# Attention score blocks: alternating long and short query tiles, and a fill between the two heads' scores

## The diff under test

The tiles of a pair come in the order 0, 7, 6, 1, 2, 5, 4, 3, and the products with the values are made for the groups (0, 7), (1, 6), (2, 5) and (3, 4), half a group in each block. A block on TensorE is now: the first head's transposes (of two blocks earlier), the first head's scores, the fill or projection, the second head's scores, the second head's transposes, and half of a group's products. Tiles 0 to 3 have both heads transposed in one burst and copied by one instruction. The fills of q and k are copied out of PSUM by ScalarE into a new buffer `wide`, and GpSimd makes the high and low parts from that, where ScalarE made the high and VectorE the low part from PSUM. The copies of the heads' outputs move from VectorE to ScalarE. There are six buffers of probabilities in place of eight and three of their transposes in place of two. The buffers of the FFN's inputs move with them, and both halves of a pair's projection come in the next pair.

```diff
-P_SLOTS = 8
-LAG_T = 4
+P_SLOTS = 6
-UNITS = {0: ("q", 0), 1: ("q", 1), 2: ("k", 0), 3: ("k", 1),
-         4: ("project", 1), 5: ("v", 0), 6: ("v", 1), 7: ("project", 0)}
+ORDER = (0, 7, 6, 1, 2, 5, 4, 3)
+GROUPS = [tuple(sorted(ORDER[2 * g:2 * g + 2])) for g in range(4)]
+PLACES = [(0, 3), (1, 2), (0, 3), (1, 2)]
+UNITS = (("q", 0), ("q", 1), ("project", 0), ("k", 0), ("k", 1), ("project", 1), ("v", 0), ("v", 1))
...
+        def tile_of(block):
+            return ORDER[block % BLOCKS]
+
+        def bursts(block):
+
+            return [(0, 1)] if tile_of(block) < 4 else [(0,), (1,)]
+
+        def bursts_before(block):
+            return block // BLOCKS * 12 + sum(len(bursts(k)) for k in range(block % BLOCKS))
...
+        def products(g):
+
+            short, long = GROUPS[g]
+            rest = [(j, 1, False, False) for j in range(short + 1, long + 1)]
+            if short == 0:
+                return [(0, 0, True, True), (0, 1, True, False)] + rest[:-1] + [(long, 1, False, True)]
+            return [(0, None, True, False)] + rest + [(j, None, False, j == short) for j in range(1, short + 1)]
+
+        def middle(g):
+
+            columns = [2 if tile is None else 1 for _, tile, _, _ in products(g)]
+            return min(k for k in range(len(columns)) if 2 * sum(columns[:k]) >= sum(columns))
...
+            def split(m, what, c):
+                i = PARTS.index((what, c))
+                high, rest = (q_high, q_low) if what == "q" else (k_high, k_low)
+                pool.wait_ge(wide_ready, (m - 1) * 4 + i + 1)
+                nc.gpsimd.tensor_scalar(high[m % 2][:, half(c)], wide[i % 2][:], 1.0, 1.0,
+                                        ALU.mult, ALU.mult).then_inc(high_ready, 1)
+                pool.wait_ge(high_ready, m * 4 + i + 1)
+                nc.gpsimd.tensor_tensor(rest[m % 2][:, half(c)], wide[i % 2][:],
+                                        high[m % 2][:, half(c)].bitcast(F32), ALU.subtract).then_inc(low_ready, 1)
...
+                for e in range(BLOCKS):
+                    for h in range(2):
+                        scale(n * BLOCKS + e, h)
+                    if UNITS[e][0] in "qk" and n + 1 < PAIRS:
+                        split(n + 1, *UNITS[e])
...
+            def take_T(block, k):
+            def take_wide(m, what, c):
+                i = PARTS.index((what, c))
+                sc.wait_ge(filled, m * 4 + i + 1)
+                at_least(sc, low_ready, m * 4 + i - 1)
+                nc.scalar.activation(wide[i % 2][:], m_ps[:], ACT.Copy,
+                                     scale=QSCALE if what == "q" else 1.0).then_inc(wide_ready, 1)
+
+            def take_heads(n, c):
+                sc.wait_ge(pv_done, n * 4 + 2 * (c + 1))
+                at_least(sc, projected, (n - 1) * 2 + c + 1)
+                nc.scalar.copy(heads[:, half(c)], o_ps[:]).then_inc(o_taken, 1)
...
-                        exps(*divmod(n * STEPS + 2 * e - 1, STEPS))
-                    for u in late_steps(n, e):
-                        take_T(u)
-                    exps(n, 2 * e)
+                    block = n * BLOCKS + e
+                    if block > 0:
+                        exps(block - 1, 1)
+                    if e == 4 and n > 0:
+                        take_heads(n - 1, 1)
+                    if e == 0 and n > 0:
+                        take_heads(n - 1, 0)
+                    if block >= 2 and len(bursts(block - 2)) > 1:
+                        take_T(block - 2, 0)
                     take_unit(n, e)
-                    if new_batch(n) and e in (4, 5):
+                    exps(block, 0)
+                    if block >= 2:
+                        take_T(block - 2, len(bursts(block - 2)) - 1)
...
-            def finish_unit(n, e):
-                what, c = UNITS[e]
-                if what in "qk" and n + 1 < PAIRS:
-                    low(n + 1, what, c, m_ps[:])
-                if (what, c) == ("project", 1) and n > 0:
-                    add(n - 1, 1)
-                if (what, c) == ("project", 0):
-                    add(n, 0)
-
-                    if e == 4 and n > 0:
-                        take_heads(n - 1, 1)
-                    if e == 7:
-                        take_heads(n, 0)
...
-                    before_this = n * BLOCKS + e - 1
-                    if before_this >= 0:
-                        denominators(*divmod(before_this, TB))
-                    row_max(n, 2 * e)
-                    if before_this >= 0:
-                        invert(*divmod(before_this, TB))
-                    mask(n, 2 * e)
-                    row_max(n, 2 * e + 1)
-                    mask(n, 2 * e + 1)
-                    finish_unit(n, e)
+                    row_max(block, 0)
+                    if block > 0:
+                        denominators(block - 1)
+                    mask(block, 0)
+                    if block > 0:
+                        invert(block - 1)
+                    if UNITS[e][0] == "project" and n > 0:
+                        add(n - 1, UNITS[e][1])
+                    row_max(block, 1)
+                    mask(block, 1)
...
+            def transposes(block, k):
+                pe.wait_ge(scaled, 2 * block + bursts(block)[k][-1] + 1)
+                at_least(pe, t_taken, bursts_before(block) + k)
+                place = 0
+                for j in range(tile_of(block) + 1):
+                    for h in bursts(block)[k]:
+                        for r in range(2):
+
+                            rows = slice(r * DH, (r + 1) * DH)
+                            last = nc.tensor.transpose(turned[:, r, place * DH:(place + 1) * DH],
+                                                       probs[(2 * block + h) % P_SLOTS][rows, tile_cols(j)],
+                                                       ident[rows, rows])
+                        place += 1
                 last.then_inc(t_ready, 1)
...
+            def values(group, second):
+                n, g = divmod(group, 4)
+                (short, _), (a, b) = GROUPS[g], PLACES[g]
+                every, some = products(g), (slice(middle(g), None) if second else slice(0, middle(g)))
+                buf = probsT[group % 3]
+                if not second:
+                    pe.wait_ge(t_taken, bursts_before(2 * group + 2))
+                for j, tile, start, stop in every[some]:
+                    if tile is None:
+                        rows, places = slice(j, j + short + 2, short + 1), slice(a, b + 1, b - a)
+                    elif tile == 0:
+                        rows, places = slice(j, j + 1), slice(a, a + 1)
+                    else:
+                        rows, places = slice(short + 1 + j, short + 2 + j), slice(b, b + 1)
                     for h in range(2):
-                        ins = nc.tensor.matmul(
-                            o_ps[h * DH:(h + 1) * DH, queries], v[n % 2][:, j, h * DH:(h + 1) * DH],
-                            probsT[two % 2][h][:, j, cols], start=start, stop=stop)
-                if end == len(blocks):
-                    ins.then_inc(pv_done, 1)
+                        last = nc.tensor.matmul(
+                            o_ps[h * DH:(h + 1) * DH, :].rearrange("p (t q) -> p t q", q=P)[:, places, :],
+                            v[n % 2][:, j, h * DH:(h + 1) * DH], buf[:, rows, h, :], start=start, stop=stop)
+                if second:
+                    last.then_inc(pv_done, 1)
...
-                        at_least(pe, added, 2 * n - 1)
+                fills = n + 1 < PAIRS
+                if what in "qk" and fills:
+
+                    if (what, c) == ("q", 0):
+                        pe.wait_ge(v_taken, n * 2 + 2)
+                    elif (what, c) == ("k", 0):
+                        if n > 0:
+                            pe.wait_ge(added, (n - 1) * 2 + 1)
+                        else:
+                            pe.wait_ge(xT_ready, 6)
                     else:
-                        pe.wait_ge(low_ready, (n + 1) * 4 + i)
+                        pe.wait_ge(wide_ready, n * 4 + PARTS.index((what, c)))
                     fill(n + 1, what, c)
...
-                    late = late_steps(n, e)
-                    for u in late[:1]:
-                        transposes(u)
-                    scores_of(n, 2 * e)
-                    scores_of(n, 2 * e + 1)
-                    for u in late[1:]:
-                        transposes(u)
+                    block = n * BLOCKS + e
+                    if block >= 2 and len(bursts(block - 2)) > 1:
+                        transposes(block - 2, 0)
+                    scores_of(block, 0)
                     unit(n, e)
-                    for back, two, first, end in (VALUES if n else VALUES_FIRST)[e]:
-                        if n >= back:
-                            values(n - back, two, first, end)
-            last_steps = (*late_steps(PAIRS, 0), *late_steps(PAIRS, 1))
-            transposes(last_steps[0])
-            values(PAIRS - 1, 2, 0, 6)
```

(167 more changed lines are left out.)

99 lines of the change are left out of this document (35 added, 64 removed).

## What the kernel has to compute

```python
h = layernorm(x)                                  # over the last axis, eps 1e-5
q, k, v = split_heads(h @ Wq, h @ Wkv)            # 16 heads of 64
s = (q * 64 ** -0.5) @ k.T                        # 1024 x 1024 for each head
p = where(j > i, 0, exp(s - max(s, all columns))) # causal; the max is not masked
o = (p @ v) / (sum(p) + 1e-8)
x = x + merge_heads(o) @ Wo + bo
x = x + ffn(layernorm(x))                         # 8 experts, 4 of them picked, and a shared one
```

## Where the time went without the edit

| what | before |
|---|---|
| time, median of three runs | 1356.72 us |
| profiled execution: time, span | 1356.77 us, 1354.9 us |
| TensorE matmul busy | 1282.8 us (95%) |
| TensorE weight load busy | 912.2 us (67%) |
| VectorE busy | 1100.6 us (81%) |
| ScalarE busy | 867.2 us (64%) |
| GpSimd busy | 443.5 us (33%) |
| chain that ended last | PE 64%, DVE 23%, ACT 6%, issue 5% |

### Its profile

How to read it: one execution, slowest core, us unless ns; L and a number is a source line. 1 busy time by engine, 2 the same in 40 slices (tenths; PEclk the granted TensorE clock), 3 DMA queues, 4 the chain that set the end, 5 groups by cost and what they waited for, 6 DMA issues and landing times.

```text
span 1354.9 us, 32723 instructions
## 1 busy us (share of the span) xinstructions
PE 1282.8 (95%) x12636; PEld 912.2 (67%) x12636; DVE 1100.6 (81%) x2265; ACT 867.2 (64%) x1907; POOL 443.5 (33%) x576
## 2 busy tenths in 40 slices
PE   4899999999999999999999999999999999969898
PEld 2566666666666666666666666666666666648787
DVE  5888888878888888888888888788888888968886
ACT  3666666776676767766666666767676676634443
POOL 3423232333333333333333333333333332322322
PEclk8999999999999999999999999999999999989999
DMA  6122222212111122222222222121112222000000
GB/s 183 48 48 48 48 48 48 48 40 48 40 33 34 46 48 48 48 48 48 49 48 48 48 48 48 40 48 36 32 38 48 48 48 64 2 1 8 17 15 24
DMA packets 34325, 59.65 MB, mean 44 GB/s; under 512 B 7104, under 2 KB 17408, under 8 KB 34176
## 3 DMA queue, kind: packets, MB, share of 16 engines
q1 hardware_dynamic: 29952, 55.50, 17.1%
q10 hardware_dynamic: 4224, 2.10, 0.5%
HBM read 5.15 MB, written 2.10 MB: 5 GB/s over the span
## 4 chain that ended last, share of the span: by engine, by line
PE 64%; DVE 23%; ACT 6%; issue 5%; POOL 1%; DMA 1%; SPq 0%; ACTq 0%; DVEq 0%; POOLq 0%
PE s_ps L901 22%; PE o_ps L927 15%; DVE neg_max L643 12%; PE turned L912 10%; PE m_ps L876 5%; ACT probs L460 4%; PE m_ps L868 3%; DVE s_ps L649 3%; PE m_ps L870 2%; PE m_ps L869 2%; PE turned L1067 2%; DVE k_low L618 1%; DVE heads L662 1%; ACT probsT L470 1%; PE turned L1057 1%
## 5 line engine op out<-in xcount | busy, mean ns | idle before, releaser
L643 DVE TENSOR_REDUCE neg_max<-s_ps 128x1 f32<-128x1024 f32 x512 | 623.9, 1219 | 74.0 <-PE s_ps L901 73.9
L380 POOL TENSOR_SCALAR probs<-probs,rden 128x640 f32<-128x640 f32 (+7 forms) x512 | 375.2, 745 | 766.6 <-DVE rden L658 766.6
L470 ACT COPY probsT<-turned 128x640 f32<-128x640 f32 (+7 forms) x512 | 327.1, 639 | 285.7 <-PE turned L912 281.8
L460 ACT ACTIVATE probs<-s_ps,neg_max 128x640 f32<-128x640 f32 (+7 forms) x512 | 381.3, 746 | 83.0 <-DVE s_ps L649 82.2
L927 PE MATMUL o_ps<-probsT,v 128*64 128x256 f32 (+1 forms) x2688 | 299.8, 359 | 2.0 <-ACT probsT L470 1.9
L912 PEld LDWEIGHTS turned<-ident,probs 64*128 64x128 f32 x4608 | 196.5, 138 | 129.7 <-issue 72.8
L901 PE MATMUL s_ps<-k_high,q_high 64*128 64x512 f32 x512 | 236.9, 463 | 16.9 <-ACT probs L460 9.8
L912 PE MATMUL turned<-ident,probs 64*128 64x64 f32 x4608 | 242.2, 228 | 9.1 <-POOL probs L380 3.5
L901 PE MATMUL s_ps<-k_high_swap,q_high_swap 64*128 64x512 f32 x512 | 237.7, 464 | 10.9 <-ACT probs L460 9.3
L927 PEld LDWEIGHTS o_ps<-probsT,v 128*64 128x64 f32 x2688 | 165.3, 137 | 105.4 <-issue 45.3
L901 PE MATMUL s_ps<-k_low,q_high 64*128 64x512 f32 x512 | 201.6, 394 | 0.0
(11 more groups left out here) (135 smaller groups left out, 1577.5 us busy)
## 6 DMA issues: line engine op xcount, KB each, us to landing
q_high_swap<-q_high SPq DMA_DIRECT2D x64, 256.0 KB, 3.5
q_low_swap<-q_low SPq DMA_DIRECT2D x64, 256.0 KB, 4.7
k_high_swap<-k_high SPq DMA_DIRECT2D x64, 128.0 KB, 2.9
k_low_swap<-k_low SPq DMA_DIRECT2D x64, 128.0 KB, 3.0
stream<-in_L_attn_x SPq DMA_DIRECT2D x4, 512.0 KB, 5.9
out<-wqk ACTq DMA_DIRECT2D x8, 256.0 KB, 2.3
wo<-in_L_attn_Wo SPq DMA_DIRECT2D x1, 512.0 KB, 6.8
wqk<-in_L_attn_Wq SPq DMA_DIRECT2D x1, 448.0 KB, 6.5
```

The lines of the kernel that those rows point to most:

```text
L380: nc.gpsimd.tensor_scalar(pr[:, 0:(t + 1) * P], pr[:, 0:(t + 1) * P], rden[:, s:s + 1], 1.0, ALU.mult, ALU.mult).then_inc(scaled, 1)
L460: nc.scalar.activation(probs[s % P_SLOTS][:, 0:(t + 1) * P], s_ps[s % 2][:, 0:(t + 1) * P], ACT.Exp, bias=neg_max[:, s:s + 1], accum_out=e ...
L470: nc.scalar.copy(buf[:, 0:t + 1, tile_cols(t % 2)].rearrange("p j (r q) -> p r j q", r=2), turned[:, :, 0:(t + 1) * DH].rearrange("p r (j ...
L643: nc.vector.tensor_reduce(neg_max[:, s:s + 1], s_ps[s % 2][:], AX.X, ALU.max, negate=True)\
```

## A guess before measuring

TensorE, busy 95% of the span, was taken to bound the long attention stage. Waits removed, 1.1 to 1.4 us a pair, less 0.4 to 0.5 added, net 0.8, about 25 us: 1332 us, 8 in 10 between 1308 and 1352.

## Timing with the edit

Slower: a run takes 0.82% more time than it did.

The kernel takes 1369.17 us (median of four runs, 1368.03 to 1371.28), the kernel before beside it 1358.3 us: ratio 1.0082, 95% interval 1.0058 to 1.0105, so it is slower by 0.8%. The forecast was 1332 us.

The account below looks back on a forecast made before the run.

Parts of the forecast that it names:

- the size of TensorE's added work: On TensorE in the attention stage: dearer score starts and one more group of products cost 0.4 to 0.5 us a pair, 13 to 16 us.
- a dearer start of the scores: On TensorE: scores that follow other work pay about 0.08 us, with one more such change in each of four long blocks.
- The waits: TensorE's waits in the attention stage, mainly between two heads' scores: removing them saves 1.1 to 1.4 us a pair, 35 to 45 us.
- The strongest way to the other side: ScalarE's in-order queue, with added copies, delays next scores 0.3 us a block beyond waits saved: about 1375 us; slower overall 0.15.
- Narrower products: On TensorE: products keep as many columns in more, narrower instructions; one more group of them is within the 0.4 to 0.5 us a pair.

## Review

### Why the prediction was wrong

- **Main cause: parting the two heads' scores cost TensorE more work than the waits it removed in the steady pairs were worth.** In a pair of heads the waits fell by 1.50 us (1.89 to 0.39), and the work rose by 1.64 us (34.15 to 35.79), 1.65 of it in the scores: they take 0.89 + 0.80 us a block around a fill, and 1.48 side by side. With the fill put between the scores in the kernel before, alone, they take 0.88 + 0.80 as well. Of these 0.21 us a block some 0.04 to 0.08 come with any other work between the scores (with transposes there, a stretch of 1.82 to 1.86 us took 1.90), and 0.12 to 0.14 with a trip of TensorE from work on 64 rows of its array to work on 128 and back. With four such trips a pair taken out of the changed kernel again by another order of the same pieces, the kernel took 1356.0 us, 0.31% below the kernel before (interval 0.9957 to 0.9981), where the changed kernel is 0.82% above it: that order is worth 15 us, more than the whole loss of 11.
- **The step that failed is the size of TensorE's added work.** The prediction put it at 0.4 to 0.5 us a pair: a dearer start of the scores, 0.08 us in each of four long blocks, and one more group of products. It is 1.64. The start was read rightly, but the second one is added in all eight blocks; and the exit, from scores to a fill, about 0.1 us, was not counted, though the kernel before shows the like in its transposes: a burst of 16 takes 0.61 us ahead of a fill and 0.52 ahead of scores. The 1.2 us a pair left out of the sum are some 38 us in 32 pairs, about the distance between the 1332 us forecast and the 1369 measured; that the two agree so well is luck, since the waits removed beyond the estimate (some 8 us) and the loss at the ends (below) about cancel.
- **The waits were forecast rightly, if a little low.** 1.1 to 1.4 us a pair was the estimate, 1.50 the outcome, and TensorE's share of the chain that ended last rose from 64% to 85%. Putting the scores side by side in the changed kernel cost 46 us (1415.3 us): the distance between them is needed there, and it is the 128-row work chosen to fill it that costs.
- **The strongest way to the other side was the wrong one, and its sum does not come out.** It was to be ScalarE, holding back the next scores with its longer queue, by 0.3 us in every block, to about 1375 us. The weight loads' waits for its exponentials fell from 71.0 to 19.5 us in all. And 0.3 us in 256 blocks are 77 us, which would have led far past 1400.
- **Narrower products were rightly counted as nearly free.** Their work without waits went from 8.84 to 9.03 us a pair, about the start of one more piece (eight a pair for seven). The 0.39 us of waits in their row are not theirs alone: the larger part is the transposes behind them waiting for ScalarE's copy.
- **Not forecast: the ends.** Some 6.9 us of the 11.6 us of span lie outside the steady pairs: 4.2 in the first pair, where TensorE is idle 7.2 us of the first 33 (5.5 before) at a granted clock of 0.84 (0.88 before), 1.7 ahead of the FFN and 1.3 in it. TensorE stood at the lower of its two levels, 1.2 in place of 2.4 GHz, for 47.7 us of the profiled span and for 35.1 in the kernel before, all of it outside the 30 pairs in between; ahead of the FFN, where TensorE is busy 15.2 of 26.2 us (15.0 of 24.6 before), the granted clock was 0.74 (0.88 before). By an estimate, 12.6 us more at half the clock are at most 6.3 us, nearly all that the ends lost. Whether the clock is the cause there or only follows the idle time no run shows. The profile of the kernel with the four trips taken out loses more still at the ends, 11.6 us with 58.7 us at the lower level, and gains 10.2 in its 30 steady pairs, 35.69 us in the mean for the 36.03 of the kernel before.

### What to carry to other kernels

When work is moved between two runs of matmuls to cover a wait, count TensorE's changes of kind in every block, in both directions: here a fill between two scores cost 0.21 us each time, 54 us in 256 blocks, against 48 us of waits removed. Keep pieces that use the array in the same way together and part the waiting pieces by as few trips as possible; then check what single buffer the new neighbours share: with one trip in every block the transposes had to wait for a copy of 1.02 us out of the one buffer they share, and the kernel took 1383.7 us. An order that pays on one engine must be put into the other engines' queues too: with the fill moved on TensorE alone the kernel before took 11% longer.

### What the runs showed of the hardware

A change between 64-row and 128-row work shows as late starts and not as idle time: the page of the profile has TensorE 95% busy before and after, while the work in a pair grew by 1.64 us. The entry into scores costs nearly as much behind transposes, which use the same 64 rows (0.31 us to the next instruction, 0.34 behind 128-row work, 0.23 inside a run); the exit, 0.32 for 0.23, is not there between scores and transposes. Nor does it belong to the rows alone: a fill's last matmul ahead of products, which use all 128 rows but 64 columns, took 0.32 us as well (611.98 to 612.30 in the kernel before). Products of 128 and of 256 columns cost the same for each column: half groups of five columns of tiles took 1.24 us both as five narrow products and as one wide and three narrow.
